# Loads over all partitions in longer rows, with the columns of y interleaved, in a fused normalisation, recurrence and ternary MLP kernel

## The chip, the core and the metric

One core of one Trainium2 chip runs the whole kernel. The metric is device time in microseconds (us), as the median of three runs; lower is better. The engines are TensorE (PE in the rows; PEld is its weight load), VectorE (DVE), ScalarE (ACT), GpSimd (POOL) and SyncE (SP). SPq and ACTq are DMA instructions issued by SyncE and ScalarE.

## What is computed

x is 16 x 1024 tokens of 256 features in float32. Each token is normalised over its features (xn). Then, cut to what matters:

```python
# attention part (P = 128, PR = 64)
t    = sum_a(xn @ W_U * W_V) + xn @ W_toP            # 128 columns
lam  = sigmoid(sigmoid(xn @ W_F) @ W_lam)            # 64
s    = scan over time: s = lam * s + t @ B_mat
attn = (t + s @ C_mat) @ W_fromP                     # 256
# feed-forward part; tern(w) = scale * round-to-{-1,0,1}(w / scale), scale = mean |w| of a row
h    = xn @ tern(w_fc).T + gate * (xn @ v.T @ fast_b.T @ u.T)   # 1024
ffn  = relu(h)**2 @ tern(w_proj).T                   # 256
out  = x + attn + ffn
```

## The kernel before

The tokens are cut into 32 tiles of 512. Features lie on the partitions for all products, tokens along the row. Every engine has its own program, written out by hand in a fixed order; semaphores tie them together. Exact float32 products are made of two or three passes of halves (names that end in _h and _l).

**Preparation** (the first 40 us or so). SyncE issues, in this order: x of tile 0 (four DMAs of 32 partitions, L307), w_fc in two halves, W_U, W_toP, W_V, W_F, C_mat twice, w_proj in four DMAs of 32 partitions, W_fromP in two DMAs of 32-word rows, x of tile 1 in four, then the residuals. ScalarE issues v, u, fast_b, B_mat, gate and W_lam (L462). ScalarE sums |w_fc| row by row (L546) and |w_proj| (L554); VectorE makes the signs (L779, L786, L827); TensorE turns them (L1008) and ScalarE or VectorE copies them out. u is transposed by TensorE, copied to uT by ScalarE (L560, L563) and multiplied with fast_b (L1048); VectorE scales the result (low_nat, L799). VectorE folds W_U and W_V to wt (L805 to L812), TensorE turns it, and VectorE copies wtT (L813). While it waits TensorE runs filler transposes (L1026).

**Statistics.** VectorE takes bn_stats of x (L663), GpSimd makes mean and variance (L399 to L408), VectorE a first guess of 1/std (L668), GpSimd three Newton steps (L411 to L414). Tile 0 is normalised by VectorE (L683), tile 1 by GpSimd (L430), the later ones by VectorE.

**Tiles 0 and 1** are transposed by TensorE (L918) straight from xn. In them the partition p of chunk c of x holds token 128 (p // 32) + 32 c + p % 32, so in_time (L279) and first_xT (L283) put runs of 32 tokens in order as xT_h (L480) and xT_l (L701) are written. **Later tiles** are turned in 32 x 32 blocks by VectorE (L690) and through DRAM by DMAs.

**A tile in the steady order** is eight steps h: hidden(h) on TensorE (L965, L971), relu (L514), square (L520, L523) on ScalarE, the split q_l (L744, L746) on VectorE, and project two steps behind (L985). Beside them run the products of the next tile (L904, L938, L939, L948, L949). y stands as y_bank[g], g = 0 and 1: partition p of bank g is column 64 (p // 32) + 32 g + p % 32. ScalarE scales it (L531), VectorE turns it back in 32 x 32 blocks (L753) and adds the residual (add_residual, L761, two halves per tile), and SyncE stores it.

Of the kernel before, what the change touches and what calls it, by code (L numbers as in the profile page):

```python
# [32 lines left out]
ALU = mybir.AluOpType  # L33
# [3 lines left out]
P = 128  # L37
TOK = 512
# [23 lines left out]
def build(nc, x, W_toP, W_U, W_F, W_V, W_lam, B_mat, C_mat, W_fromP, fast_b, w_fc, w_proj, u, v, gate, out):  # L62
# [12 lines left out]
    x_b = x.rearrange("b t d -> (b t) d").rearrange("(n t s) (b f) -> n b s t f", t=TB, s=32, b=4)  # L75
    x_n = x.rearrange("b t d -> (b t) d").rearrange("(n a c s) d -> n a s c d", a=4, c=CH, s=32)
    out_b = out.rearrange("b t d -> (b t) d").rearrange("(n t s) (b f) -> n b s t f", t=TB, s=32, b=4)

# [4 lines left out]
    with ExitStack() as ctx:  # L83
# [3 lines left out]
        def sem(name):  # L87
# [104 lines left out]
        w_loaded = {n: sem(f"w_loaded_{n}") for n in ("u", "fc0", "fc1", "v", "b", "low", "gate", "mat",  # L192
                                                  "proj", "from")}
        x_loaded = [sem(f"x_loaded{n}") for n in range(2)]
# [82 lines left out]
        def in_time(row):  # L277

            return row.rearrange("p (a c s) -> p c a s", a=4, c=CH)  # L279

        def first_xT(half):

            return m_bank[half][:, :].rearrange("p (c a s) -> p c a s", a=4, c=CH)  # L283

# [15 lines left out]
        def _(sp):  # L300
            def load(dst, src, name):
                sp.dma_start(dst, src).then_inc(w_loaded[name], 16)

            def load_x(i, slot):
                for a in range(4):
                    src = x_n[i, a] if isinstance(i, int) else x_n[bass.ds(i, 1), a].rearrange("n s c d -> s (n c) d")
                    sp.dma_start(xbuf[32 * a:32 * a + 32, slot, :, :], src).then_inc(x_loaded[slot], 16)  # L307

            load_x(0, 0)
            for n in range(2):  # L310
                load(wfc_nat[:, 4 * n:4 * n + 4, :], w_fc.rearrange("(n h p) d -> n p h d", n=2, p=P)[n], f"fc{n}")
            load(wu_nat[:, :, :], W_U.rearrange("(k p) n a -> p k (n a)", p=P), "u")
# [5 lines left out]
            load(cc_nat[PR:P, :], C_mat, "mat")  # L318
            for b in range(4):
                load(wpj_nat[32 * b:32 * b + 32, :, :],  # L320
                     w_proj.rearrange("(b g r) h -> b r g h", b=4, g=KD)[b], "proj")
            for g in range(KD):
                load(wfrom_nat[:, g * P:(g + 1) * P].rearrange("p (b r) -> p b r", b=4),
                     W_fromP.rearrange("p (b g r) -> g p b r", b=4, g=KD)[g], "from")
            load_x(1, 1)
# [134 lines left out]
        def _(act):  # L460
# [3 lines left out]
            load(v_nat[:, :], v, "v")  # L464
            load(u_nat[:, :, :], u.rearrange("(h p) r -> p h r", p=P), "low")
            load(fb_nat[:, :], fast_b, "low")
# [82 lines left out]
            def sums_of_proj(g):  # L549
                act.wait_ge(w_loaded["proj"], 16 * 4)  # L550
                act.wait_ge(abs1_done, H)
                if g:
                    act.wait_ge(abs2_done, g)
                act.activation(abs_out, wpj_nat[:, g, :], ACT.Abs, accum_out=s2[:, g:g + 1]).then_inc(abs2_done, 1)  # L554
# [4 lines left out]
            sums_of_fc(range(4, H))  # L559
            act.activation(uT[:, 1 * TOK:2 * TOK], written("u1")[0:R, :], ACT.Copy).then_inc(taken["u1"], 1)  # L560
            act.activation(uz_nat[:, :, PR:P], written("v")[:, 0:KD * 4 * R].rearrange("p (k n) -> p k n", k=KD),
                           ACT.Copy).then_inc(taken["v"], 1)
            act.activation(uT[:, 0 * TOK:1 * TOK], written("u0")[0:R, :], ACT.Copy).then_inc(taken["u0"], 1)  # L563
            act.wait_ge(w_loaded["mat"], 16 * 4)
# [85 lines left out]
        def _(dve):  # L650
# [8 lines left out]
            def moments(i, k):  # L659
                dve.wait_ge(x_loaded[k % 2], ring_dma(i, k % 2, 2, PUTS))  # L660
                dve.wait_ge(var_done, at(i, 1, 0))
                for c in range(CH):
                    dve.bn_stats(stats[:, c, :], xbuf[:, k % 2, c, :]).then_inc(bn_done, 1)  # L663
# [91 lines left out]
            def add_residual(i, k):  # L755
                dve.wait_ge(res_loaded[k % 2], ring_dma(i, k % 2, 2, PUTS))
                dve.wait_ge(stored[k % 2], at(i, PUTS // 2, -(PUTS // 2) * (k % 2)))
                dve.wait_ge(yblk_done, at(i, KD, KD))
                for j in range(2):
                    ts = slice(j * TB // 2, (j + 1) * TB // 2)  # L760
                    dve.tensor_tensor(obuf[:, k % 2, ts, :], yblk[:, ts, :, :].rearrange("p t k r -> p t (k r)"),  # L761
                                      xres[:, k % 2, ts, :], ALU.add).then_inc(added, 1)

# [68 lines left out]
            below(sign2, wpj_nat, s2_neg, range(0, 1), below2_done)  # L832
            dve.wait_ge(w_loaded["from"], 16 * KD)
            dve.tensor_tensor(wfrom_s[:, :], wfrom_nat[:, :], written("s2")[:, 0:D], ALU.mult).then_inc(taken["s2"], 1)
            signs(sign2, wpj_nat, s2_half, range(0, 1), below2_done, sign2_ready)
# [350 lines left out]
```

## Time and profile before

| | before |
|---|---|
| median of three runs | 769.61 us (769.47 to 770.17) |
| profiled execution | 770.07 us |
| its span | 768.0 us |
| TensorE busy | 752.0 us (98%), 3364 matmuls |
| VectorE busy | 622.9 us (81%) |
| ScalarE busy | 598.4 us (78%) |
| GpSimd busy | 244.2 us (32%) |
| mean granted TensorE clock | 0.991 of full speed |
| DMA | 86.06 MB in 199616 packets, 142448 of them under 512 B |

The span runs from the first to the last instruction; the rest of the profiled execution's time lies around it. Matmuls are pipelined, so each row of a 512-column matmul shows 0.39 us while one starts every 0.23 us; busy time of TensorE is therefore read together with what it waits for.

### The profile page before, as it was taken

Reading aid. Unit: us, or ns where it says so; the run is one execution under the profiler, and the core shown is the slowest. Engines: PE = TensorE matmul, PEld = TensorE weight load, DVE = VectorE, ACT = ScalarE, POOL = GpSimd, SP = SyncE. Lnnn points to the kernel's source line nnn. Section 1 sums busy time; section 2 is a strip of 40 time slices with the busy share of each in tenths; the row PEclk is TensorE's granted clock in tenths of the full one; section 3 lists DMA queues with packets and bytes.
Section 4 is the critical chain, followed back from the end, with each engine's and each line's share of the span. In section 5 each row is a group of like instructions: output and inputs, shape, how many; then the busy total and the mean of one; then the engine's idle time right before and its main releaser. Section 6 shows DMA issues by size and latency. Waiting matters only on the chain.

```text
span 768.0 us, 11798 instructions
## 1 busy us (share of the span) xinstructions
PE 752.0 (98%) x3364; PEld 624.7 (81%) x3364; DVE 622.9 (81%) x1128; ACT 598.4 (78%) x1032; POOL 244.2 (32%) x729
## 2 busy tenths in 40 slices
PE   7989999999999999999999999999999999999996
PEld 6878888888888888888888888888888888888885
DVE  3978888888888888888888888888888888888754
ACT  3667797787788788779778778877877877877885
POOL 2653322233332233332223333223333222333000
PEclk8899999999999999999999999999999999999999
DMA  9414455544445544445554444554444555353322
GB/s 222 99 40 117 103 126 137 135 90 116 104 106 138 138 119 102 108 99 124 137 136 91 117 105 105 135 138 123 98 110 101 120 137 138 84 123 78 79 50 56
DMA packets 199616, 86.06 MB, mean 112 GB/s; under 512 B 142448, under 2 KB 191232, under 8 KB 199552
## 3 DMA queue, kind: packets, MB, share of 16 engines
q1 hardware_dynamic: 196928, 84.90, 46.2%
q10 hardware_dynamic: 2624, 0.41, 0.3%
q8 instruction: 27, 0.44, 0.2%
q14 instruction: 37, 0.30, 0.1%
HBM read 52.77 MB, written 32.51 MB: 111 GB/s over the span
## 4 chain that ended last, share of the span: by engine, by line
PE 96%; ACT 1%; DMA 1%; issue 1%; DVE 1%; SPq 0%; DVEq 0%; ACTq 0%
PE bank L965 30%; PE bank L985 30%; PE bank L904 23%; PE bank L971 8%; PE bank L939 1%; PE bank L938 1%; PE bank L948 1%; PE bank L949 1%; DMA wfc_nat<-L_ffn_w_fc 1%; PE bank L1008 1%; ACT q_buf L546 1%; PE bank L1048 0%; PE bank L1026 0%; DVE xn L683 0%; PE bank L918 0%
## 5 line engine op out<-in xcount | busy, mean ns | idle before, releaser
L514 ACT ACTIVATE r_buf<-bank,s 128x512 f32<-128x512 f32 x256 | 174.7, 682 | 103.7 <-PE bank L971 102.9
L746 DVE TENSOR_TENSOR q_l<-q_buf,q_h 128x512 fp32r<-128x512 f32 x256 | 174.1, 690 | 64.5 <-ACT q_h L523 61.2
L985 PE MATMUL bank<-q_h,tern 128*128 128x512 f32 x512 | 199.4, 389 | 0.6 <-DVE q_l L746 0.6
L965 PE MATMUL bank<-xT_h,tern 128*128 128x512 f32 x512 | 199.5, 390 | 0.0
L965 PE MATMUL bank<-xT_l,tern 128*128 128x512 f32 x512 | 199.2, 389 | 0.0
L985 PE MATMUL bank<-q_l,tern 128*128 128x512 f32 x512 | 199.2, 389 | 0.0
L520 ACT ACTIVATE q_buf<-r_buf 128x512 f32<-128x512 f32 x256 | 161.9, 632 | 8.0
L399 POOL TENSOR_TENSOR mean<-stats 128x4 f32<-128x4 f32 x32 | 6.6, 206 | 399.5 <-DVE stats L663 388.5
L985 PEld LDWEIGHTS bank<-q_h,tern 128*128 128x128 f32 x512 | 96.1, 188 | 20.9 <-DVE q_l L746 1.0
L985 PEld LDWEIGHTS bank<-q_l,tern 128*128 128x128 f32 x512 | 96.1, 188 | 19.8
L965 PEld LDWEIGHTS bank<-xT_l,tern 128*128 128x128 f32 x512 | 96.1, 188 | 19.8
L965 PEld LDWEIGHTS bank<-xT_h,tern 128*128 128x128 f32 x512 | 96.1, 188 | 19.8
L971 PE MATMUL bank<-z_st,low_st 128*128 128x512 f32 x256 | 99.8, 390 | 0.0
L523 ACT ACTIVATE q_h<-r_buf 128x512 fp32r<-128x512 f32 x160 | 98.5, 616 | 0.0
L704 DVE TENSOR_TENSOR xT_l<-xT,xT_h 128x512 fp32r<-128x512 f32 x60 | 38.8, 689 | 33.1 <-ACT xT_h L484 33.1
L971 PEld LDWEIGHTS bank<-z_st,low_st 128*128 128x128 f32 x256 | 48.1, 188 | 9.9
L683 DVE TENSOR_SCALAR xn<-xbuf,mean,rstd 128x256 f32<-128x256 f32 x124 | 43.5, 416 | 11.2 <-POOL rstd L414 11.2
L761 DVE TENSOR_TENSOR obuf<-yblk,xres 128x512 f32<-128x512 f32 x64 | 41.4, 687 | 4.3
L663 DVE BATCH_NORM_STATS2 stats<-xbuf 128x6 f32<-128x256 f32 x128 | 44.7, 411 | 0.0
L411 POOL TENSOR_TENSOR newton<-rstd 128x4 f32<-128x4 f32 x96 | 34.7, 362 | 30.3 <-DVE rstd L668 25.3
L753 DVE STREAM_TRANSPOSE yblk<-yT 128x512 f32<-128x512 f32 x64 | 41.5, 688 | 2.6 <-ACT yT L531 2.6
L744 DVE CAST q_h<-q_buf 128x512 fp32r<-128x512 f32 x96 | 40.4, 421 | 3.3 <-ACT q_buf L520 2.3
(148 smaller groups left out, 1216.8 us busy)
## 6 DMA issues: line engine op xcount, KB each, us to landing
xbuf<-L_attn_x SPq DMA_DIRECT2D x128, 128.0 KB, 4.1
xres<-L_attn_x SPq DMA_DIRECT2D x128, 128.0 KB, 2.9
out<-obuf SPq DMA_DIRECT2D x124, 128.0 KB, 2.8
turned<-xblk SPq DMA_DIRECT2D x120, 128.0 KB, 2.5
xT<-turned SPq DMA_DIRECT2D x30, 512.0 KB, 4.5
wfc_nat<-L_ffn_w_fc SPq DMA_DIRECT2D x2, 512.0 KB, 6.9
wpj_nat<-L_ffn_w_proj SPq DMA_DIRECT2D x4, 256.0 KB, 8.0
wu_nat<-L_attn_W_U SPq DMA_DIRECT2D x1, 512.0 KB, 7.5
```

The source lines that it names most:

```text
L514: act.activation(r_buf[:, h % 2, :], p_bank[h % 2][:, :], ACT.Relu, scale=s1[:, h:h + 1]).then_inc(r_done, 1)
L520: act.activation(q_buf[:, h % QR, :], r_buf[:, h % 2, :], ACT.Square).then_inc(q_done, 1)
L523: act.activation(q_h[:, h % QR, :], r_buf[:, h % 2, :], ACT.Square).then_inc(qh_act_done, 1)
L663: dve.bn_stats(stats[:, c, :], xbuf[:, k % 2, c, :]).then_inc(bn_done, 1)
L683: dve.tensor_scalar(to, row, mean[:, c:c + 1], rstd[:, c:c + 1], ALU.subtract, ALU.mult).then_inc(xn_done, 1)
L746: dve.tensor_tensor(q_l[:, h % QR, :], q_buf[:, h % QR, :], q_h[:, h % QR, :], ALU.subtract).then_inc(ql_done, 1)
L753: dve.transpose(yblk[:, :, g, :], yT[:, g, :].rearrange("p (t s) -> p t s", s=32)).then_inc(yblk_done, 1)
L761: dve.tensor_tensor(obuf[:, k % 2, ts, :], yblk[:, ts, :, :].rearrange("p t k r -> p t (k r)"), xres[:, k % 2, ts, :], ALU.add).then_inc(a ...
L904: ins = pe.matmul(dst, w, m, start=start and n == 0, stop=stop and n == 3 * len(parts) - 1)
L965: pe.matmul(p_bank[h % 2][:, :], tern1[:, kd, cols], m[:, k % 2, kd, :], start=(kd == 0 and m is xT_h), stop=False)
L971: pe.matmul(p_bank[h % 2][:, :], low_st[:, h * P:(h + 1) * P], z_st[:, k % 2, :], start=False, stop=True).then_inc(p_ready, 1)
L985: ins = pe.matmul(y_bank[g][:, :], tern2[:, h, g * P:(g + 1) * P], m[:, h % QR, :], start=(opens and m is q_h), stop=(h == H - 1 and m is ...
```

## The change

x of tiles 0 and 1 is loaded by one DMA each over 128 partitions, partition p taking the four tokens 4 p to 4 p + 3 as one row of 4 KB; it has semaphores of its own (x_first). The time order then comes out with a step of four words: in_time writes xT_h and xT_l of these tiles at every fourth word. w_proj is loaded as two DMAs over 128 partitions, partition p of DMA g taking row 2 p + g, each with its own semaphore, and the sums of the first no longer wait for the second. So column 2 p + g of y is now partition p of y_bank[g]. W_fromP is loaded by one DMA in rows of 1 KB, and its scaling reads every second word to match. add_residual reads yblk with the two g alternating, and writes in order. u is loaded with partition p holding rows 8 p to 8 p + 7 as one run of 512 B (before: 1024 runs of 64 B), and its two copies write uT at every eighth word. The later tiles, the products and the order of instructions on every engine stay.

```diff
+    x_p = x.rearrange("b t d -> (b t) d").rearrange("(n s c) d -> n s c d", s=P, c=CH)
...
-            return row.rearrange("p (a c s) -> p c a s", a=4, c=CH)
+            return row.rearrange("p (s c) -> p c s", c=CH)
...
-            return m_bank[half][:, :].rearrange("p (c a s) -> p c a s", a=4, c=CH)
+            return m_bank[half][:, :].rearrange("p (c s) -> p c s", c=CH)
...
             def load_x(i, slot):
+                if turned_by_pe(i):
+                    sp.dma_start(xbuf[:, slot, :, :], x_p[i]).then_inc(x_first[slot], 16)
+                    return
                 for a in range(4):
...
-            for b in range(4):
-                load(wpj_nat[32 * b:32 * b + 32, :, :],
-                     w_proj.rearrange("(b g r) h -> b r g h", b=4, g=KD)[b], "proj")
-            for g in range(KD):
-                load(wfrom_nat[:, g * P:(g + 1) * P].rearrange("p (b r) -> p b r", b=4),
-                     W_fromP.rearrange("p (b g r) -> g p b r", b=4, g=KD)[g], "from")
+            load(wpj_nat[:, 0, :], w_proj.rearrange("(p g) h -> g p h", g=KD)[0], "proj0")
+            load(wpj_nat[:, 1, :], w_proj.rearrange("(p g) h -> g p h", g=KD)[1], "proj1")
+            load(wfrom_nat[:, :], W_fromP, "from")
...
-            load(u_nat[:, :, :], u.rearrange("(h p) r -> p h r", p=P), "low")
+            load(u_nat[:, :, :], u.rearrange("(p h) r -> p h r", p=P), "low")
...
-                act.wait_ge(w_loaded["proj"], 16 * 4)
+                act.wait_ge(w_loaded[f"proj{g}"], 16)
...
-            act.activation(uT[:, 1 * TOK:2 * TOK], written("u1")[0:R, :], ACT.Copy).then_inc(taken["u1"], 1)
+            act.activation(uT[:, :].rearrange("r (p h) -> r h p", h=H)[:, 4:8, :],
+                           written("u1")[0:R, :].rearrange("r (h p) -> r h p", h=4), ACT.Copy).then_inc(taken["u1"], 1)
...
-                    dve.tensor_tensor(obuf[:, k % 2, ts, :], yblk[:, ts, :, :].rearrange("p t k r -> p t (k r)"),
-                                      xres[:, k % 2, ts, :], ALU.add).then_inc(added, 1)
+                    dve.tensor_tensor(obuf[:, k % 2, ts, :].rearrange("p t (r k) -> p t r k", k=KD), yblk[:, ts, :, :].rearrange("p t k r -> p t r k"),
+                                      xres[:, k % 2, ts, :].rearrange("p t (r k) -> p t r k", k=KD), ALU.add).then_inc(added, 1)
...
-            dve.tensor_tensor(wfrom_s[:, :], wfrom_nat[:, :], written("s2")[:, 0:D], ALU.mult).then_inc(taken["s2"], 1)
+            dve.tensor_tensor(wfrom_s[:, :].rearrange("k (g p) -> k g p", g=KD), wfrom_nat[:, :].rearrange("k (p g) -> k g p", g=KD),
+                              written("s2")[:, 0:D].rearrange("k (g p) -> k g p", g=KD), ALU.mult).then_inc(taken["s2"], 1)
```

## Rows read from the trace of the kernel before

**Rows 1.** Waits after 48 us: who waited for whom, total us, times, longest.

```profile
PE bank L985 <- DVE q_l L746: 0.6, 1, 0.6
```

**Rows 2.** Chain of waits, first 25 us: start us, us, what.

```profile
2.10 0.43 SPq L307
...
2.58 6.04 DMA wfc_nat<-L_ffn_w_fc
...
13.63 0.48 ACT uT L563
...
23.04 2.02 DVE xn L683 x4
```

**Rows 3.** Timeline, 8 to 23 us: start, us, engine, line, operation [idle before].

```profile
8.47 1.91 PE L1026 MATMUL bank<-ident 128*128 128x128 f32 x16
...
14.21 3.56 PE L1048 MATMUL bank<-fb_nat,uT 16*128 16x16 f32 x16 [3.83 <-ACT uT L563]
...
16.46 0.20 POOL L408 TENSOR_TENSOR var_half<-var_eps,c_minus_half 128x4 f32<-128x4 f32 x1
...
18.02 0.16 DVE L668 TENSOR_SCALAR rstd<-var_eps 128x4 int32<-128x4 int32 x1
...
18.61 3.62 PE L1026 MATMUL bank<-ident 128*128 128x128 f32 x16
...
22.30 0.20 POOL L414 TENSOR_TENSOR rstd<-rstd,newton 128x4 f32<-128x4 f32 x1
...
22.69 0.42 DVE L813 COPY wtT<-bank 128x256 f32<-128x256 f32 x1 [0.81 <-PE bank L1008]
```

**Rows 4.** Windows: stretch, us, busy per engine, granted clock, DMA share, GB/s.

```profile
4.00:5.00 1.00, 1.00 (x7) 1.00 (x6) 0.00 (x0) 0.97 (x1) 0.00 (x0) 1.00 1.23 188
...
6.00:8.00 2.00, 2.00 (x19) 1.75 (x18) 0.00 (x0) 0.00 (x0) 0.00 (x0) 1.00 0.73 206
...
9.00:11.00 2.00, 1.38 (x13) 1.15 (x11) 0.17 (x1) 1.81 (x9) 0.00 (x0) 1.00 1.08 389
...
14.20:23.70 9.50, 9.49 (x44) 9.46 (x45) 7.00 (x17) 3.66 (x9) 6.73 (x25) 0.50 0.96 195
...
43.25:47.76 4.51, 2.47 (x15) 1.88 (x15) 0.90 (x4) 2.36 (x5) 3.77 (x13) 1.00 0.37 116
```

**Rows 5.** Timeline, 24 to 49 us.

```profile
24.97 1.39 DVE L663 BATCH_NORM_STATS2 stats<-xbuf 128x6 f32<-128x256 f32 x4
...
26.84 1.28 DVE L701 TENSOR_TENSOR xT_l<-bank,xT_h 128x512 fp32r<-128x512 f32 x2
...
31.90 0.16 DVE L668 TENSOR_SCALAR rstd<-var_eps 128x4 int32<-128x4 int32 x1
...
44.73 1.06 PE L918 MATMUL bank<-ident,xn 128*128 128x128 f32 x8 [1.48 <-issue]
...
46.90 0.17 DVE L668 TENSOR_SCALAR rstd<-var_eps 128x4 int32<-128x4 int32 x1 [3.61 <-POOL var_half L408]
...
48.96 0.51 PE L904 MATMUL bank<-xT_h,wf_h 128*128 128x512 f32 x1
```

**Rows 6.** DMA to landing, us: x issued 2.5 to 3 us; w_fc (min/median/max).

```profile
xbuf<-L_attn_x SPq DMA_DIRECT2D x1, 128.0 KB, 3.7
...
DMA to landing us min/median/max: 6.0/6.9/7.8
```

**Rows 7.** VectorE by shape, first 48 us: busy us, mean ns.

```profile
L805 DVE TENSOR_TENSOR wu_nat<-wu_nat,wv_all 128x512 f32<-128x512 f32 x2 | 1.3, 684 | 0.0
...
L812 DVE TENSOR_TENSOR wt_l<-wt_nat,wt_h 128x256 fp32r<-128x256 f32 x1 | 0.4, 425 | 0.0
```

**Rows 8.** Timeline of a steady tile, 409 to 418 us.

```profile
412.87 1.38 DVE L683 TENSOR_SCALAR xn<-xbuf,mean,rstd 128x256 f32<-128x256 f32 x4 [0.37 <-POOL rstd L414]
...
414.86 0.69 DVE L746 TENSOR_TENSOR q_l<-q_buf,q_h 128x512 fp32r<-128x512 f32 x1 [0.60 <-ACT q_h L523]
...
417.18 0.39 PE L985 MATMUL bank<-q_h,tern 128*128 128x512 f32 x1
```

## What the change was predicted to do, before it was run

> **What bounds the kernel now.** I read the waits of everything after 48 us first. TensorE waits 0.6 us there in all [rows 1], and the page has it busy 98% of the span, so from 48 us to the last tile its own matmuls are the length. A change to loads of tiles 0 and 1 and of weights can then only move the moment at which that stream starts, or slow VectorE so much that TensorE has to wait. So the question is what sets the start.
>
> The chain of waits followed back from the end gives the early part [rows 2]: the first half of w_fc lands at 8.62 us, eight sums of |w_fc| follow on ScalarE, then two copies of the transposed u (the second ends at 14.11), then TensorE's small u products, and the normalisation of tile 0 on VectorE starts at 23.04. The timeline shows what stands between [rows 3]: TensorE had finished its filler transposes at 10.38, sat idle until 14.21, and then ran everything at half rate (16 filler transposes took 1.91 us before and 3.62 us after). The windows say it too: granted clock 0.50 (1.2 GHz) from 14.2 to 23.7 [rows 4], 1.00 (2.4 GHz) in other stretches. The guess of 1/std for tile 0 (L668) waits behind low_nat, which waits for those slow products, and comes at 18.02. GpSimd's Newton steps need from there to 22.50, and the weight path on VectorE needs 21.88 plus 0.42 for wtT, which waited another 0.81 for TensorE [rows 3]. Either lets the normalisation start at 23.0.
>
> From 23.04 on VectorE is the path. It works on through the statistics of tile 1 (24.97), xT_l of tile 0 (26.84) and the second half of the signs to the guess for tile 1 (31.90). GpSimd's Newton steps and its normalisation of tile 1 follow, and TensorE, which has waited 1.48 us for them, transposes tile 1 at 44.73. GpSimd's statistics of tile 2 release VectorE's guess at 46.90, q_l and xT_l of tile 1 run behind it, and the end of xT_l releases TensorE at 48.96 [rows 5]. Nothing in this second part waits for a DMA.
>
> **The change, part by part.** *x of tile 0.* Four DMAs of 32 partitions become one of 128 with 4 KB rows. SyncE issues three instructions fewer ahead of w_fc (w_fc could be issued at about 1.2 instead of 2.58 us), but the DMA engines were busy (share 1.23 from 4 to 5 us), so what counts is when x is out of the way. The last x DMA was issued at 2.10 and landed after 3.7, at 5.8 us; w_fc's first half followed at 8.62, its second half, issued at about 3.1, after 7.8, at 10.9 [rows 2, 6]. Moved by then: x 0.52 MB plus about 0.15 MB of small loads on ScalarE's queue. At 4 to 5 us the rate was 188 GB/s; at 9 to 11 us, with W_U in 2 KB rows over all partitions among the traffic, it was 389 GB/s at a lower DMA share [rows 4]. Beginning at about 1.35 us, 0.67 MB at 188 GB/s are done at 4.9, at 389 GB/s at 3.1: between 0 and 1.8 us. *u* helps in the same place: its 1024 rows of 64 B become 128 of 512 B, and they shared the engines with x. I take 1.5 us, near the upper end, since the row at 389 is of the shape that x now gets. W_fc keeps its own 2.8 us after x. The bounds I keep are 0 and 2.5 (a larger one if w_fc's rows also run faster without 64 B rows beside them).
>
> On this point the Trainium skill (SBUF — State Buffer, section on the DMA port swizzle) says that a transfer over 32 partitions reaches only half of the 16 ports, and that separate DMAs to other partitions do not make up for it; the rates of 188 and 389 agree. By its figures (189 and 328 GB/s at 1 MiB) the gain of x would be about 1.5 us, an estimate that nothing here needs.
>
> *What follows from 1.5 us.* The sums are back to back and wait for both halves, so they end 1.5 earlier, and u's copies at 12.6. TensorE's idle stretch shrinks from 3.83 to 2.3 us. Whether the clock then still falls is the largest single term. Two rows bound it: 3.83 us of unbroken idleness were followed by 0.50; between 43.25 and 47.76 it was busy 2.47 of 4.51 us, with a longest idle stretch of 1.48, and the clock stayed at 1.00 [rows 4, 5]. 2.3 lies between and nearer to the second, so I take that it stays up. The u products then take 1.8 instead of 3.56 us (12.7 to 14.5), low_nat is no longer waited for, and the guess for tile 0 waits for GpSimd's var_half instead: 16.66 less 1.5 is 15.2. From the guess to the end of the Newton steps was 4.48 us: 19.7. The weight path from the guess took 3.86 (18.02 to 21.88) plus 0.42: 19.5, with TensorE no longer late, since its 16 fillers end by about 17.3. The normalisation starts at about 19.8 instead of 23.04: **3.2 us earlier**, of which 1.7 are the clock. If the clock falls, the same chain gives 1.5.
>
> *Second part.* It hangs on no DMA, as long as x of tile 1 is there when its statistics start, now at about 21.8. At 24.97 they followed xn without waiting for the load [rows 5], and the load is now issued behind six instructions fewer and less traffic, so I cost it at nothing; without that cover each late microsecond would cost one. The 3.2 us are then carried whole to 48.96, and the matmul stream behind it only shifts.
>
> *w_proj, W_fromP.* Three issues fewer on SyncE ahead of x of tile 1, beside the three of x. ScalarE's sums of w_proj start sooner, but no step of the path above waits for them: nothing in the sum, and cover for the other shifts. If they did not come sooner, they would still not be late, as VectorE asks for them behind xT_l of tile 0. The scaling of W_fromP reads every second word in one short instruction, ahead of VectorE's 3.61 us wait at 46.90 [rows 5]: nothing.
>
> *New strides.* Three places now step through memory: u's two copies write at 32 B steps, xT_h and xT_l of tiles 0 and 1 are written (and xT_h read) at 16 B steps, and each residual addition reads yblk alternately 128 B apart, 64 instructions in all. No row of the trace has a step of 16 B or more, so the price is bounded: below by zero (same elements, same types; a gain is excluded because nothing is taken away), above by one more pass per element. For VectorE that is (684 - 425) ns for 256 elements, 0.52 us per 512 [rows 7]; for ScalarE at most the 0.48 of a copy again [rows 2]. On the path lie both u copies (0.96), two xT_l of tile 0 (1.04), two of tile 1 (1.04) and the two last additions behind the last matmul (1.04): 4.1 us in all. xT_h is hidden: in tile 0 by a VectorE busy until 26.84, in tile 1 by the wait until 46.90. I take zero, by the instructions nearest in kind: two-operand work on 512 elements takes 684 ns [rows 7] and 0.69 us [rows 8], whichever buffers it reads.
>
> Against this stands the Trainium skill (SBUF — State Buffer, section Specifications): at least two hits on a 16-byte line are needed for full bandwidth, and each cross to a new line costs. All three places break that rule; no run or row here shows it. It is the first rival, priced above from rows.
>
> *Residual additions in the middle tiles.* One pass more would add 1.04 us per tile. Behind them VectorE had idled 0.37 us before xn and 0.60 before q_l, and that q_l, done at 415.55, was used at 417.18 [rows 8]. That is 2.6 us of cover, so a doubled price stays hidden; what is late next would be q_l of h = 3, at more than 2.6 us per tile.
>
> **The rivals.** *Strides cost (slower).* Place: u's copies, xT_l of tiles 0 and 1, the last additions. At one extra pass: +4.1. The longer copies also stretch TensorE's idleness to 3.3 us, so the clock probably falls: -1.5 + 4.1 = +2.6, 772.2. With the clock up, -3.2 + 4.1 = +0.9, 770.5. It decides from about 1.4 times the present per-element time (clock down) or 1.8 (clock up). For it: every access is a new line. Against: no row of this trace.
> *The clock falls anyway.* -1.5: 768.1. For it: 2.3 us of idleness is longer than any that left the clock up.
> *The loads don't land sooner.* If w_fc's own pace (206 GB/s at a DMA share of only 0.73 [rows 4]) and not x sets its landing, w_proj and W_fromP come earlier for nothing: 769.6. Against: x and u take fewer, longer rows ahead of it.
> *VectorE late in every tile.* More than 2.6 us per pair of additions, times 31: 775 and far above.
>
> **How the numbers follow.** The profiled execution took 770.07 us, 768.0 of them the span; the median of the three runs is 0.46 below it. All terms are differences in the span, so they are taken off the median: 769.6 - 3.2 = **766.4**. Chances: this case 0.40 (own range 765.4 to 767.4: loads 0.5 to 2.5 us earlier, 1.7 for the clock); clock falls 0.14; loads no sooner 0.09; strides priced with clock down 0.18 and up 0.10; strides priced in part (ScalarE alone, or less than 1.4 times) 0.06, near 768; late in every tile 0.03. The range 765.2 to 772.3 takes in all but the last, parts of the tails and the upper side of the strides. A measurement of this kernel can tell about 0.2%, 1.5 us, from no change, so the line runs at 768.1. Faster: 0.40 + 0.07 + 0.02 = 0.49. Same: 0.07 + 0.09 + 0.10 + 0.03 = 0.29. Slower: 0.22.
>
> **What would show it.** In the profile after: w_fc's first half landing near 7.1 us, the sums at once after it; granted clock 1.00 from 12 to 20 us and the u products in 1.8 us; the guess at 15.2; xn of tile 0 at 19.8; TensorE's gate product of tile 1 at 45.8; L761 and L701 at their old 0.65 to 0.69 us, and no TensorE waits behind it. It is wrong if L701 or L761 take over 0.9 us, if the clock is 0.50 after 13 us, or if w_fc lands after 8 us.

## The result, and the profile after

| | before | after |
|---|---|---|
| median of 20 runs each (us) | 770.15 (769.43 to 772.02) | 768.84 (767.26 to 770.03) |
| profiled execution (us) | 770.07 | 770.03 |
| its span (us) | 768.0 | 768.1 |

The ratio of after to before is 0.9976, with a 95% interval of 0.9969 to 0.9984. The kernel is faster by 0.24%, about 1.8 us of 770.15, where 0.42% (3.2 us) were forecast; the ratio weighs all runs, and the medians alone lie 1.3 us apart. The profiled execution is the longest of its kernel's 20 and shows no gain in its span, which makes it a good place to see what ate the gain.

The first view of after is the chain of waits over the first 70 us (start us, us, what):

```profile
1.67 6.80 DMA wfc_nat<-L_ffn_w_fc
...
10.63 0.97 ACT uT L561
11.70 0.97 ACT uT L565
12.76 3.56 PE bank L1055 x16
...
21.58 2.01 DVE xn L689 x4
...
25.47 2.06 DVE xT_l L707 x2
...
47.07 2.01 DVE xT_l L707 x2
49.12 3.02 PE bank L911 x12
```

The first of these rows is the second half of w_fc, landing at 8.47 us. Against [rows 2] the second u copy ends 1.4 us earlier (12.67 for 14.11), but each copy now takes 0.97 instead of 0.48 us. The pair of xT_l, 1.28 us before [rows 5], now takes 2.06. The last line is the gate product of tile 1, where TensorE's unbroken stream starts: 49.12, where [rows 5] have 48.96.

The timeline of after (start, us, engine, line, operation, in brackets the idle time before it):

```profile
6.05 0.42 ACT L547 ACTIVATE q_buf<-wfc_nat 128x256 f32<-128x256 f32 x1 [0.50 <-DMA wfc_nat<-L_ffn_w_fc]
...
7.93 1.91 PE L1033 MATMUL bank<-ident 128*128 128x128 f32 x16
...
10.53 1.06 ACT L561 ACTIVATE uT<-bank 16x512 f32<-16x512 f32 x1
...
12.76 3.56 PE L1055 MATMUL bank<-fb_nat,uT 16*128 16x16 f32 x16 [2.92 <-ACT uT L565]
...
16.56 0.16 DVE L674 TENSOR_SCALAR rstd<-var_eps 128x4 int32<-128x4 int32 x1
...
17.16 3.62 PE L1033 MATMUL bank<-ident 128*128 128x128 f32 x16
...
21.58 2.00 DVE L689 TENSOR_SCALAR xn<-xbuf,mean,rstd 128x256 f32<-128x256 f32 x4
```

ScalarE's sums start at 6.05, where w_fc's first half landed at 8.62 before [rows 2]. TensorE still stands idle for 2.92 us ahead of the u products (3.83 before), and they take the same 3.56 us as in [rows 3]: the windows of after show the half rate, 0.50 (1.2 GHz), from the products on. Their columns are the stretch, its length, the busy time of PE, PEld, DVE, ACT and POOL, granted clock, DMA share and GB/s:

```profile
9.60:12.70 3.10, 0.24 (x3) 0.00 (x0) 2.96 (x12) 3.07 (x8) 1.25 (x7) 0.88 1.01 361
12.70:22.00 9.30, 9.24 (x43) 9.23 (x44) 5.72 (x14) 3.70 (x9) 5.54 (x20) 0.50 0.85 215
```

Groups of instructions by shape in after (columns: line, engine, operation, count; busy us, mean ns; idle before):

```profile
L767 DVE TENSOR_TENSOR obuf<-yblk,xres 128x512 f32<-128x512 f32 x64 | 42.8, 712 | 4.3
L710 DVE TENSOR_TENSOR xT_l<-xT,xT_h 128x512 fp32r<-128x512 f32 x60 | 38.8, 688 | 33.4 <-ACT xT_h L485 33.4
...
L707 DVE TENSOR_TENSOR xT_l<-bank,xT_h 128x512 fp32r<-128x512 f32 x4 | 4.1, 1082 | 0.0
L481 ACT ACTIVATE xT_h<-bank 128x512 fp32r<-128x512 f32 x4 | 4.0, 1122 | 7.9 <-PE bank L925 7.9
```

The same view of before, for the three that changed:

```profile
L761 DVE TENSOR_TENSOR obuf<-yblk,xres 128x512 f32<-128x512 f32 x64 | 41.4, 687 | 4.3
...
L701 DVE TENSOR_TENSOR xT_l<-bank,xT_h 128x512 fp32r<-128x512 f32 x4 | 2.6, 682 | 0.0
...
L480 ACT ACTIVATE xT_h<-bank 128x512 fp32r<-128x512 f32 x4 | 2.2, 596 | 4.8 <-PE bank L918 4.8
```

L767 is the residual addition that reads yblk alternately 128 B apart: 712 ns, and 687 before. L707 and L481 step by 16 B in tiles 0 and 1: 1082 and 1122 ns, and 682 and 596 before. L710 does L707's arithmetic for the middle tiles in rows without a step, at 688. So one of the three strided places was nearly free, and two cost half as much again or more.

### The profile page after: what moved, and what is told of

Its sections match the earlier page's. It is cut to its first block, busy times and chain, and to the rows that moved or that the text cites. A ratio compares the mean times of both kernels' runs of the same rounds, so it can differ in the third digit from the quotient of the medians.

```text
span 768.1 us, 11789 instructions
## 1 busy us (share of the span) xinstructions
PE 751.4 (98%) x3364; PEld 623.9 (81%) x3364; DVE 625.9 (81%) x1128; ACT 600.9 (78%) x1032; POOL 244.5 (32%) x729
## 4 chain that ended last, share of the span: by engine, by line
PE 94%; POOL 2%; DVE 2%; DMA 1%; ACT 1%; issue 0%; SPq 0%; DVEq 0%; POOLq 0%
PE bank L992 30%; PE bank L972 30%; PE bank L911 22%; PE bank L978 7%; PE bank L956 1%; PE bank L946 1%; PE bank L945 1%; PE bank L955 1%; DMA wfc_nat<-L_ffn_w_fc 1%; POOL xn L431 1%; DVE xT_l L707 1%; PE bank L1055 0%; PE bank L1033 0%; POOL newton L412 0%; ACT q_buf L547 0%
## 5 line engine op out<-in xcount | busy, mean ns | idle before, releaser
L710 DVE TENSOR_TENSOR xT_l<-xT,xT_h 128x512 fp32r<-128x512 f32 x60 | 38.8, 688 | 33.4 <-ACT xT_h L485 33.4
L767 DVE TENSOR_TENSOR obuf<-yblk,xres 128x512 f32<-128x512 f32 x64 | 42.8, 712 | 4.3
L414 POOL TENSOR_TENSOR newton<-newton,c_three_half 128x4 f32<-128x4 f32 x96 | 40.9, 426 | 7.5
```

The source lines that it names most:

```text
L767: dve.tensor_tensor(obuf[:, k % 2, ts, :].rearrange("p t (r k) -> p t r k", k=KD), yblk[:, ts, :, :].rearrange("p t k r -> p t r k"), xres ...
```

## The experiments

The theory after this result: VectorE and ScalarE pay in SBUF for a step of four fp32 words (16 B) or more, the loads bring more than forecast, and the idle time of TensorE ahead of the u products decides on the clock of the stretch behind it. The letters in the expectations name theories and rivals, and each expectation says what its letters stand for. Ratios are to the kernel before, run beside it on the same chip; kernels that ran on different chips are compared by these ratios.

**The price of a step alone.** A kernel of its own in one execution, four instructions of each form on 512 elements per partition, here in shorthand:

```
step(o, k): every k-th word of a buffer of 512 k words
v(step(o, 1), step(a, 1), step(b, 1))   # L95   VectorE, contiguous
v(step(o, 1), step(a, 2), step(b, 1))   # L96   read at step 2
v(step(o, 1), step(a, 4), step(b, 1))   # L97   read at step 4
v(step(o, 4), step(a, 1), step(b, 1))   # L101  written at step 4
v(o as t r k, pairs(a), b as t r k)     # L103  reads alternate, 32 words apart
v(o at 4, ps, b at 4)                   # L105  PSUM in, two SBUF operands at step 4
v(o, ps at 4, b)                        # L114  step 4 on the PSUM operand
f(step(oa, k), pa)                      # L130 to L133  ScalarE from PSUM, k = 1, 2, 4, 8
f(oa, pa at 4)                          # L140  ScalarE, PSUM read at step 4
```

> Prices of the steps by themselves, on constant data; the kernel computes nothing of the reference, it only runs each form of instruction four times, VectorE and ScalarE at once on buffers of their own, and the transposes of TensorE. Theory S (it is the distance between neighbouring elements that costs, wherever it stands): 512 elements take 0.69 us on VectorE contiguous and at a step of 2 words, over 1.0 us for any operand at a step of 4 or 8 words, and over 1.0 us for the yblk order too, whose neighbours lie 32 words apart. Theory W (only writing at a step costs): 0.69 us for every read, over 1.0 us for writes at 4 and 8 words, 0.69 us for the yblk order. Theory L (a line once read stays at hand, so what costs is a new line for each element): reads at 4 and 8 words cost, the yblk order, which goes to and fro between two lines, does not. ScalarE by the same: 1.06 us instead of 0.57 where it writes at 8 words; the theories differ for its reads. TensorE writing PSUM at a step of 4 words: under 0.02 us more per transpose of 128 columns if the PSUM write port is free, twice the time if not.

Groups by line, VectorE and then ScalarE (busy us, mean ns):

```profile
L97 DVE TENSOR_TENSOR o<-a,b 128x512 f32<-128x512 f32 x4 | 4.3, 1075 | 0.1
L101 DVE TENSOR_TENSOR o<-a,b 128x512 f32<-128x512 f32 x4 | 4.3, 1072 | 0.1
...
L105 DVE TENSOR_TENSOR o<-ps,b 128x512 f32<-128x512 f32 x4 | 4.3, 1063 | 0.1
...
L103 DVE TENSOR_TENSOR o<-a,b 128x512 f32<-128x512 f32 x4 | 2.8, 693 | 0.1
...
L96 DVE TENSOR_TENSOR o<-a,b 128x512 f32<-128x512 f32 x4 | 2.8, 692 | 0.1
...
L95 DVE TENSOR_TENSOR o<-a,b 128x512 f32<-128x512 f32 x4 | 2.8, 691 | 24.8 <-PE ps L69 24.7
...
L114 DVE TENSOR_TENSOR o<-ps,b 128x512 f32<-128x512 f32 x4 | 2.8, 691 | 0.1
```

```profile
L132 ACT ACTIVATE oa<-pa 128x512 f32<-128x512 f32 x4 | 4.4, 1107 | 0.1
...
L131 ACT ACTIVATE oa<-pa 128x512 f32<-128x512 f32 x4 | 2.5, 634 | 0.1
...
L130 ACT ACTIVATE oa<-pa 128x512 f32<-128x512 f32 x4 | 2.4, 598 | 0.1
L140 ACT ACTIVATE oa<-pa 128x512 f32<-128x512 f32 x4 | 2.4, 597 | 0.1
```

Contiguous work took 691 ns on VectorE (L95). A step of 4 costs 0.38 us per 512 elements there, read or written; step 8 costs hardly more (1087 and 1094), and two stepped operands no more than one (1063). Step 2 is free. ScalarE pays 0.51 us at step 4 and 0.04 at step 2. The order in which the additions read yblk is free (693), and so is a step of 4 on a PSUM operand. This is theory L: S fails at the alternating read, W at the stepped reads. TensorE's transposes of 128 columns took 272 ns contiguous, 272 writing PSUM at step 4 and 274 reading SBUF at step 8.

On this point the Trainium skill (SBUF — State Buffer, section Specifications) wants two accesses to a line for full bandwidth and says that each cross to a new one costs. The trace agrees at step 2 (692) and at step 4 (1075); for reads that alternate between two lines, where every access crosses to another, it shows no cost (693), and the measurement decides.

**u's form undone.**

```diff
-            load(u_nat[:, :, :], u.rearrange("(p h) r -> p h r", p=P), "low")
+            load(u_nat[:, :, :], u.rearrange("(h p) r -> p h r", p=P), "low")
...
-            act.activation(uT[:, :].rearrange("r (p h) -> r h p", h=H)[:, 4:8, :],
-                           written("u1")[0:R, :].rearrange("r (h p) -> r h p", h=4), ACT.Copy).then_inc(taken["u1"], 1)
+            act.activation(uT[:, 1 * TOK:2 * TOK], written("u1")[0:R, :], ACT.Copy).then_inc(taken["u1"], 1)
...
```

> The changed kernel with u alone as it was: 1024 rows of 64 B, copies to uT in order. Theory A (u's rows weigh little, the steps of its copies cost 0.93 us on the path): w_fc's first half still lands near 6 us, both uT copies take 0.57 us, the small u products start about 0.9 us earlier than 12.76, the median is about 0.9 us below the changed kernel's, ratio to the kernel before near 0.997 minus 0.001. Theory B (u's short rows held up x and w_fc): w_fc's first half lands 0.8 to 1.3 us later, near 7 us, and the time is that of the changed kernel within 0.5 us.

Measured 767.24 us (766.86 to 768.2), ratio 0.9964 (0.9952 to 0.9977). Timeline:

```profile
10.54 0.57 ACT L561 ACTIVATE uT<-bank 16x512 f32<-16x512 f32 x1
...
11.85 1.93 PE L1053 MATMUL bank<-fb_nat,uT 16*128 16x16 f32 x16 [1.15 <-ACT uT L564]
...
18.86 1.66 DVE L687 TENSOR_SCALAR xn<-xbuf,mean,rstd 128x256 f32<-128x256 f32 x4 [0.18 <-POOL rstd L415]
```

That is theory A: w_fc's first half lands at 6.3 us, the products start 0.9 us earlier and run at full rate. TensorE's idle stretch shrinks to 1.15 us; the copies account for 0.9 us of that, and the rest is that its fillers ended later in this run (10.70 us for 9.84). By the trace u's longer rows cost more than they brought; in the time the intervals of the two ratios overlap.

**x's form undone.** Four DMAs of 32 partitions again, and xT_h and xT_l of tiles 0 and 1 in runs of 32 words.

```diff
-            return row.rearrange("p (s c) -> p c s", c=CH)
+            return row.rearrange("p (a c s) -> p c a s", a=4, c=CH)
...
-                if turned_by_pe(i):
-                    sp.dma_start(xbuf[:, slot, :, :], x_p[i]).then_inc(x_first[slot], 16)
-                    return
...
```

> The changed kernel with x of tiles 0 and 1 alone as it was: four DMAs of 32 partitions each, runs of 32 tokens. Theory A (x's one DMA brings w_fc some 1.5 us earlier, and its order costs 0.75 us in xT_l of tile 0 and 0.8 us in xT_l of tile 1): w_fc's first half lands near 7.5 us, L701's pair takes 1.28 us again, and the time is within 0.5 us of the changed kernel's. Rival (the loads gain nothing from x's form, only from u's): w_fc lands at 6 us still, and the kernel is 1.5 us faster than the changed one.

Measured 771.08 us (770.09 to 772.16), ratio 1.0011 (1.0002 to 1.002). Chain of waits:

```profile
2.58 6.34 DMA wfc_nat<-L_ffn_w_fc
...
14.37 0.97 ACT uT L562
15.43 3.56 PE bank L1049 x16
```

W_fc's first half is back at 8.92 us, so x alone carries the gain of the loads. What is left on the path is u's stepped copies, and the kernel is slower than before. It was expected within 0.5 us of the changed kernel, and is 0.35% (2.7 us) above it by the ratios: the loads were still undervalued.

**w_proj, W_fromP and the order of y undone.**

```diff
-            load(wpj_nat[:, 0, :], w_proj.rearrange("(p g) h -> g p h", g=KD)[0], "proj0")
-            load(wpj_nat[:, 1, :], w_proj.rearrange("(p g) h -> g p h", g=KD)[1], "proj1")
+            for b in range(4):
+                load(wpj_nat[32 * b:32 * b + 32, :, :],
+                     w_proj.rearrange("(b g r) h -> b r g h", b=4, g=KD)[b], "proj")
...
```

> The changed kernel with w_proj, W_fromP and the columns of y alone as they were. Theory A (nothing on the path waits for these loads, and the alternating read of yblk costs 0.025 us per addition behind cover): time of the changed kernel within 0.3 us, the addition back at 687 ns, w_proj landing several microseconds later, ScalarE waiting for it, and still no later start of the normalisation. Rival (the lighter traffic of w_proj is part of the gain): slower than the changed kernel by 0.5 us or more.

Measured 768.62 us (767.39 to 769.29), ratio 0.9977 (0.9968 to 0.9986), as with them. This third of the change is worth nothing that these runs can tell, though w_proj's first sum on ScalarE starts at 17.4 us without it and at 13.9 with it.

**The reordering moved to the PSUM side.** The same loads; where an engine copies from PSUM into SBUF, it now steps through PSUM and writes SBUF without a gap.

```diff
-            return row.rearrange("p (s c) -> p c s", c=CH)
+            return row.rearrange("p (s c) -> p s c", c=CH)
...
-            return m_bank[half][:, :].rearrange("p (c s) -> p c s", c=CH)
+            return m_bank[half][:, :].rearrange("p (c s) -> p s c", c=CH)
...
-            act.activation(uT[:, :].rearrange("r (p h) -> r h p", h=H)[:, 4:8, :],
-                           written("u1")[0:R, :].rearrange("r (h p) -> r h p", h=4), ACT.Copy).then_inc(taken["u1"], 1)
+            act.activation(uT[:, :].rearrange("r (p h) -> r p h", h=H)[:, :, 4:8],
+                           written("u1")[0:R, :].rearrange("r (h p) -> r p h", h=4), ACT.Copy).then_inc(taken["u1"], 1)
...
```

> The changed kernel's loads, with every new step moved to the PSUM side, where reading at a step of 4 words cost nothing by itself: xT_h, xT_l and uT are written in order and their PSUM source is read across the chunks. Theory A (the steps gave back what the loads brought): uT copies near 0.57 us each, the pair of xT_l 1.28 us in both tiles, so 0.93 + 0.75 + 0.8 = 2.5 us come off the path of the changed kernel's profile; 766.4 us, ratio to the kernel before near 0.995, and less where the clock then falls later or not at all. Rival (VectorE and ScalarE pay for the short inner run of four as well, or something else holds tile 1): the pair of xT_l stays above 1.8 us or the gate product of tile 1 stays at 49 us, and the ratio stays at 0.998.

Measured 765.29 us (765.1 to 766.62), ratio 0.9935 (0.9923 to 0.9948). Timeline, and below it the window behind the products:

```profile
11.08 0.57 ACT L565 ACTIVATE uT<-bank 16x512 f32<-16x512 f32 x1
...
11.75 1.92 PE L1055 MATMUL bank<-fb_nat,uT 16*128 16x16 f32 x16 [1.06 <-ACT uT L565]
...
14.10 0.17 DVE L674 TENSOR_SCALAR rstd<-var_eps 128x4 int32<-128x4 int32 x1
...
18.63 1.66 DVE L689 TENSOR_SCALAR xn<-xbuf,mean,rstd 128x256 f32<-128x256 f32 x4
...
22.08 1.28 DVE L707 TENSOR_TENSOR xT_l<-bank,xT_h 128x512 fp32r<-128x512 f32 x2
...
27.14 0.16 DVE L674 TENSOR_SCALAR rstd<-var_eps 128x4 int32<-128x4 int32 x1
...
44.20 0.50 PE L911 MATMUL bank<-xT_h,wf_h 128*128 128x512 f32 x1
```

```profile
14.00:18.00 4.00, 4.00 (x23) 4.00 (x22) 3.75 (x8) 2.67 (x6) 3.01 (x11) 0.57 1.04 238
```

All three prices are gone (uT 0.57, xT_l 0.64 each), and the gate product of tile 1 starts at 44.20. Between this kernel and the changed one lie 0.41% (0.9976 less 0.9935), 3.2 us: that is what the steps cost, with the clock that was lost with them. In this run the clock still falls, but behind the products, where it costs nothing: from the guess to xn are 4.53 us, and 4.52 in the run with 34 fillers below, whose fillers behind the products ran at full rate (1.91 us for 16, 3.53 here).

**x over all partitions in short rows.** The kernel above, with x in rows of 1 KB instead of 4 KB, still one DMA over 128 partitions.

```diff
-    x_p = x.rearrange("b t d -> (b t) d").rearrange("(n s c) d -> n s c d", s=P, c=CH)
+    x_p = x.rearrange("b t d -> (b t) d").rearrange("(n c s) d -> n s c d", s=P, c=CH)
...
-            return row.rearrange("p (s c) -> p s c", c=CH)
+            return row
...
-            return m_bank[half][:, :].rearrange("p (c s) -> p s c", c=CH)
+            return m_bank[half][:, :]
```

> As the kernel with the steps on the PSUM side, but x of tiles 0 and 1 comes in 1 KB rows over all 128 partitions (partition p holding tokens p, 128 + p, 256 + p, 384 + p), so that nothing in these tiles is out of order at all. Theory P (what brought w_fc 2.6 us earlier is that a DMA covers all partitions and is one instruction): x lands at 4.3 us, w_fc's first half near 6.0, as with 4 KB rows, same time within 0.3 us. Theory R (it is the 4 KB rows): x lands near 5.5 us, w_fc near 7.5, and the kernel is 1 to 1.5 us slower than the one with 4 KB rows.

Measured 765.3 us (765.23 to 766.26), ratio 0.9935 (0.9923 to 0.9948), the same, with w_fc's first half landing 5.1 us after its issue at 1.2. It is not the length of the rows, and this form needs no reordering in these tiles. The windows from 4 to 5 us, of after and of this kernel, the last two numbers being DMA share and GB/s:

```profile
4.00:5.00 1.00, 1.00 (x7) 1.00 (x6) 0.00 (x0) 0.94 (x1) 0.00 (x0) 1.00 1.06 357
```

```profile
4.00:5.00 1.00, 1.00 (x7) 1.00 (x5) 0.00 (x0) 0.82 (x1) 0.00 (x0) 1.00 1.09 376
```

With four DMAs of 32 partitions they show 188 GB/s in before [rows 4] and 212 with x undone. So the data moves faster, and w_fc is not only issued sooner (at 1.20 for 2.58 us); how much the earlier issue adds by itself no run separates. The gain stands out from the spread: in the eight profiled kernels with x in one DMA and w_fc in its old rows, the first of w_fc's sums starts at 5.98 to 6.39 us; in the three with four DMAs, one of them shown further down, at 8.64, 8.94 and 10.45.

The Trainium skill (SBUF — State Buffer, sections on the DMA port swizzle and on issuing two DMAs) says that 32 partitions reach half of the ports and that separate DMAs don't make up for it. The trace agrees: at the same bytes in rows of the same 1 KB, 188 and 212 GB/s with the four DMAs stand against 376 with the one.

**More filler for TensorE: changed kernel, PSUM side, and before.** Filler transposes ahead of the u products (16 in every kernel so far) hold TensorE busy while ScalarE finishes its copies.

```diff
-            run_in(16)
+            run_in(40)   # changed kernel; 34 and 24 with the PSUM side; 48 in the kernel before
```

> The changed kernel as it is, with 40 filler transposes in place of 16, which cover its 2.9 us of idleness. Theory C (the changed kernel lies at 769.1 us where the clock falls at the idleness and at 767.4 where it falls later or not): all runs near 767.4 or below, ratio to the kernel before 0.9960 to 0.9965. If the clock has nothing to do with the two groups of times, both groups stay: 767.4 and 769.1.

> As the kernel with the steps on the PSUM side, with 34 filler transposes in place of 16 ahead of the small u products, so that TensorE is busy until uT is there. Theory C (idleness of 2 us here still lets the clock fall in some executions, and each costs up to 1.7 us): the clock stays at 1.00 through the u products and the fillers behind them in every run, granted clock of the whole 0.996 or more, times within 0.3 us of each other, median up to 1 us lower. Rival (the clock's fall no longer matters once the steps are gone, as GpSimd and VectorE set the start): same median within 0.3 us.

> The kernel with its reordering on the PSUM side, and 24 filler transposes instead of 16 (34 delayed the u products by 0.85 us). Fillers end at about 11.5 us, when the copies of u are ready. Theory L: u products start at 11.6 to 11.8 us at full clock, xn of tile 0 at 18.2 to 18.6, granted clock of the whole 0.995 to 0.999 in every run, median 764.7 to 765.3, with no run above 766. Rival (the filler only moves the point at which the clock falls): 765.3 and as wide a spread as without it.

> The kernel before with 48 instead of 16 filler transposes ahead of TensorE's small u products, so that TensorE is busy up to about 14.0 us, where its input comes at 14.1. Theory L (the rest of the gain that was forecast is the clock): the granted clock is 1.00 from 12 to 22 us, the u products take 1.9 us instead of 3.56, xn of tile 0 starts at 21.2 to 21.6 instead of 23.04, the gate product of tile 1 at 47.2 to 47.5 instead of 48.96, and the time falls by 1.3 to 1.8 us, to about 768.6. Rival (clock and start are apart; the clock falls later in the start whatever fills this gap): the clock falls a few us later, as it did in the run with u's old form, and the time falls by less than 0.7 us.

| kernel | fillers | us | ratio (95%) | granted clock of the whole, by run |
|---|---|---|---|---|
| changed | 40 | 767.63 (767.23 to 768.03) | 0.9962 (0.9948 to 0.9976) | 0.996 to 0.999 |
| PSUM side | 34 | 765.88 (765.73 to 766.37) | 0.9941 (0.9929 to 0.9954) | 0.995 to 0.999 |
| PSUM side | 24 | 765.42 (765.13 to 765.61) | 0.9932 (0.9919 to 0.9945) | 0.995 to 0.996 |
| before | 48 | 769.73 (767.52 to 772.03) | 0.9989 (0.9978 to 1.0) | 0.993 to 0.996 |

Timeline of TensorE in the changed kernel with 40 fillers:

```profile
13.34 1.95 PE L1055 MATMUL bank<-fb_nat,uT 16*128 16x16 f32 x16
```

The changed kernel's own 20 runs fall into two groups: 7 with a granted clock of 0.995 or more, median 767.42, and 13 below, median 769.07. With 40 fillers only the first group is left in its five runs, though the u products then start 0.7 us behind the copies (13.34 for 12.67). So the clock is a term of about 1.6 us in the changed kernel, and in 13 of 20 runs it was lost. Only one of the 20 was profiled; the groups are put down to the products because all six profiled runs with a granted clock of 0.995 or more over the whole had the products in 1.92 to 1.95 us, and all six below in 3.04 to 3.56.

In the kernel before, the fillers did their part, but in the profiled run w_fc's first half landed 1.8 us later than in [rows 2]. Chain of waits:

```profile
2.58 7.84 DMA wfc_nat<-L_ffn_w_fc
```

TensorE, filled up to 13.5, then waited 2.51 us, and its products took 3.45. The expected 1.3 to 1.8 us were not reached; the median fell by 0.9, with an interval that touches no change. The price of the clock in the kernel before stays open; that one landing of w_fc can move by 1.8 us between runs of the same loads is the finding.

On the PSUM side 24 fillers are as good as 16, with a narrower spread; the expected 764.7 to 765.3 is just missed. With 34 the clock holds through the products and behind them, and the median is 0.6 us higher and not lower: the fillers end behind the copies, and the products start at 12.60 for 11.75. Once the steps are gone, a clock that holds longer buys nothing more.

**The steps avoided by the order of the hidden units.** Units interleaved on the partitions (w_fc in rows of 4 KB per half), contiguous u copies, TensorE reading w_proj's signs at a step of 8.

```diff
-            load(wfc_nat[:, 0:4, :], w_fc.rearrange("(n h p) d -> n p h d", n=2, p=P)[0], "fc0")
+            load(wfc_nat[:, 0:4, :], w_fc.rearrange("(p n h) d -> n p h d", n=2, p=P)[0], "fc0")
...
-                turn(f"proj{n}", [sign2[:, m % 2, (2 * n + m // 2) * P:(2 * n + m // 2 + 1) * P] for m in range(4)])
+                turn(f"proj{n}", [sign2[:, m % 2, :].rearrange("p (q h) -> p h q", h=H)[:, 2 * n + m // 2, :] for m in range(4)])
```

> The stepped copies of u are undone in another way: hidden units are interleaved on the partitions (w_fc in rows of 8 KB, TensorE reads the signs of w_proj at a step of 8), and ScalarE copies u contiguously. Theory L (a step of 4 words and over costs VectorE and ScalarE in SBUF, TensorE nothing; x carries the gain of the loads): copies of u 0.57 us each, w_fc's halves land as in the changed kernel (4.8 to 6.8 us after issue), projections no slower, xT_l still 2.06 us for two, time 766.9 to 767.6. Rival (TensorE pays for weights read at a step of 8 where it streams): projections of the weight path longer by over 0.3 us and the time 768.3 or more; rival (w_fc in longer rows lands sooner): w_fc's first half at most 4.3 us after issue and the time 766.5 or less.

Measured 768.38 us (767.98 to 769.84), ratio 0.9971 (0.996 to 0.9981), slower than expected. Timeline of TensorE, one run of sign transposes and the products:

```profile
13.08 3.12 PE L1053 MATMUL bank<-fb_nat,uT 16*128 16x16 f32 x16 [2.33 <-ACT uT L564]
...
38.12 1.50 PE L1013 MATMUL bank<-ident,sign 128*128 128x128 f32 x12
```

Twelve sign transposes take 1.50 us, as before (1.47), so TensorE does not pay for the step. W_fc in longer rows didn't land sooner: 6.3 and 7.3 us after issue for its halves, where u's undone form had 5.1 and 6.7. That is later than in any other kernel with x in one DMA, but one profiled execution can't tell it from the spread seen above, so the cause stays open. The products came late and partly at half rate.

**TensorE's idle time and the products behind it**, from the profiled runs (idle us, us of the 16 products): PSUM side with 24 fillers 1.03, 1.93; PSUM side 1.06, 1.92; u undone 1.15, 1.93; x in short rows 1.37, 1.92; y undone 2.11, 3.04; hidden order 2.33, 3.12; before with fillers 2.51, 3.45; after 2.92, 3.56; before 3.83, 3.56; x undone 6.07, 3.56.

## Why the forecast came out wrong in size

The starts of the main steps in three profiled executions, in us:

| step | before | after | PSUM side |
|---|---|---|---|
| u products | 14.21 | 12.76 | 11.75 |
| guess, tile 0 | 18.02 | 16.56 | 14.10 |
| xn, tile 0 | 23.04 | 21.58 | 18.63 |
| xT_l, tile 0 | 26.84 | 25.47 | 22.08 |
| guess, tile 1 | 31.90 | 31.29 | 27.14 |
| gate product, tile 1 | 48.96 | 49.12 | 44.20 |
| span | 768.0 | 768.1 | 763.2 |

*What bounds the kernel: right.* The span moves with the start of the gate product in all three columns (4.92 us and 4.9 between the last two). The stream behind it is its own length.

*The step that failed: "New strides", the sentence "I take zero".* The bound above it was nearly the truth for the copies: 0.40 us per xT_l (1082 less 682) against the 0.52 of the bound, and 0.49 per uT against 0.48. It came six times on the path: in both uT, both xT_l of tile 0 and both of tile 1. From the PSUM-side column to after, 1.01 us arise at the products, 0.76 at xT_l of tile 0 (25.47 to 31.29 is 5.82, 22.08 to 27.14 is 5.06) and 0.77 between the guess of tile 1 and the gate product (17.83 and 17.06): 2.54 in all. Another 1.94 arise between the products and xn, the clock that was lost in this run: TensorE's idle stretch is 1.86 us longer, 1.01 of it by the copies and 0.85 because the fillers ended sooner (9.84 for 10.69), which the steps have no part in. The last 0.44 lie between xn and xT_l, of which xn itself took 0.34; their cause stays open. That is the whole 4.92. Over all runs it is 3.2, and with the clock up about 2.4: the first group's 767.42 is 0.9965 of the kernel before, and the PSUM side's median 0.9934 of its own. The reason given for zero, "whichever buffers it reads", compared instructions that all read without a step. The prediction's first rival was the better guide, except at the additions: 712 against 687 on average of the 64, and the last two, behind the last matmul, took 1.29 us together in both kernels, so the tail had nothing of the 1.04 allowed.

*The loads: direction and cause right, size too small.* 1.5 us were taken of bounds from 0 to 2.5. The kernel with the steps out of the way has its u products 2.46 us earlier, at the upper bound. The argument, x out of the way of w_fc, held: undoing x alone gave all of it back (8.92 for the first half), and x over all partitions in 1 KB rows kept it. The part "u helps in the same place" is not borne out; without u's form the halves landed after 5.1 and 6.7 us, with it after 4.8 and 6.8.

*The clock, the second step that failed: "I take that it stays up" held in 7 of 20 runs, by their granted clocks.* The forecast idle stretch was 2.3 us. In after it was 2.92, since the copies are longer and the 16 fillers ended earlier too (7.93 + 1.91, before 8.47 + 1.91 [rows 3]). And 2.11 to 2.51 us in other kernels were already followed by products of 3.04 to 3.45, so at the forecast 2.3 us most of the clock's gain would have been lost as well, and the choice by the nearer row was wrong by itself. With both fixed, the PSUM side has what was forecast of the clock and the loads, and more: 0.65%, 5.0 us, against 3.2.

*The rivals.* "Strides cost" named the right places but one, and its own sum works with measured terms: -2.46 for the loads, with the clock down, and +2.54 give +0.1, which is the difference of the two spans. Its threshold of 1.4 times for a loss was passed (1082 to 682 is 1.59), and the kernel was still not slower, because the loads brought a microsecond more and the additions cost nothing. "The clock falls anyway" came true beside it, not instead of it. That the kernel came out faster at all is in part luck: the loads brought a microsecond more than the 1.5 costed, and that makes up in part for steps that were put at nothing. That the loads land no sooner is refuted. VectorE is not late in the middle tiles: the waits of TensorE behind 48 us hold [rows 1]'s 0.6 and the 0.8 of xT_l in tile 1, as this row of after's groups by shape has it:

```profile
L911 PE MATMUL bank<-xT_h,wf_h 128*128 128x512 f32 x64 | 25.1, 392 | 2.4 <-issue 1.6 <-DVE xT_l L707 0.8
```

*w_proj, W_fromP at nothing: right*, 0.9977 without them and 0.9976 with them.

## What to carry to other kernels

A load that is one DMA over all partitions pays even when nothing waits for it itself, because of what is queued behind it; but see where the new order in SBUF has to be undone, and do that on a PSUM operand or in a step of at most two words. Price an access pattern that the trace doesn't show with one small kernel, or take the dearer bound where it stands several times on the path. The best version here keeps x in one DMA over 128 partitions and steps only through PSUM: 765.3 us against 770.4.

## What the runs showed of the hardware

- Step through SBUF on VectorE: 512 fp32 elements took 691 ns at step 1, 692 at 2, 1075 at 4, 1094 at 8; a second stepped operand cost nothing more. On ScalarE writing: 598, 634, 1107, 1123.
- A step of 4 on a PSUM operand was free on VectorE (691) and ScalarE (597), as were TensorE's writes to PSUM at step 4 (272) and its reads of SBUF at step 8 (274).
- Alternating between two places 128 B apart cost nothing on its own (693) and 25 ns per addition in the kernel, on average of 64; the last two additions took the same 1.29 us with and without it.
- From 4 to 5 us, with x coming over 32 partitions at a time, the DMAs moved 188 to 212 GB/s; with x in one DMA over 128, 357 (rows of 4 KB) and 376 (rows of 1 KB).
- The 16 u products took 1.92 to 1.95 us behind idle stretches of TensorE up to 1.37 us, 3.04 to 3.45 behind 2.11 to 2.51, and 3.56 behind 2.92 and more.
- W_fc's first half, issued at 2.58 us behind the same loads, took 6.04 us to land in one run and 7.84 in another.
